# First batch of an FFN up stage: main columns multiplied ahead of the outlier columns

## The diff under test

The first batch is handled apart from the others. As soon as ten steps of VectorE's quantisation are through (the main columns are written then), TensorE turns three blocks into one bank; ScalarE copies them as the high part, TensorE subtracts that from the bank by a product with minus the identity, and ScalarE copies what is left as the low part. The gate's sums then take these three blocks for all pieces; the outliers are turned between the first and second piece, split by ScalarE and VectorE as before, and their 9 products end the sums. The fillers are 24 ahead of the turning in place of 42, and the 14 behind it are gone.

```diff
+                def turn_main():
+                    pe.wait_ge(quantized, MAIN_WRITTEN)      # 10
+                    for k in range(KC - 1):
+                        last = pe.matmul(psA(0)[:, k * P:(k + 1) * P], A[:, 0, k * P:(k + 1) * P], ident[:], start=k == 0,
+                                         stop=k == KC - 2, is_transpose=True)
+                    last.then_inc(S["main_psum"], 1)
+                def subtract_main():
+                    pe.wait_ge(S["main_hi"], 1)
+                    pe.matmul(psA(0)[:, 0:MAIN], minus[:], ATh[:, 0, 0:KC - 1], start=False, stop=True,
+                              skip_group_check=True).then_inc(S["main_rest"], 1)
+                def turn_outliers():
+                    pe.wait_ge(S["a_ready"], 1)
+                    pe.transpose(psA(1)[:, MAIN:D], A[:, 0, MAIN:D], ident[:]).then_inc(S["at_psum"], 1)
+                def first_gate():
+                    pe.wait_ge(S["main_hi"], 1)
+                    pe.wait_ge(S["main_lo"], 1)
+                    for i, (c, n) in enumerate(IC):
+                        for k in range(KC - 1):
+                            mm3(pe, gate[:, c:c + n], ATh[:, 0, k], ATl[:, 0, k], W[0][0][:, k, c:c + n],
+                                W[0][1][:, k, c:c + n], k == 0, False)
+                        if i == 0:
+                            turn_outliers()
+                    pe.wait_ge(S["at_hi"], 1)
+                    pe.wait_ge(S["at_lo"], 2)
+                    for c, n in IC:
+                        k = KC - 1
+                        last = mm3(pe, gate[:, c:c + n], ATh[:, 0, k], ATl[:, 0, k], W[0][0][:, k, c:c + n],
+                                   W[0][1][:, k, c:c + n], False, True)
+                    return last
...
-                keep_clock(pe, up, ident, 42)
-                turn(0, 0)
-                keep_clock(pe, up, ident, 14)
+                keep_clock(pe, up, ident, 24)
+                turn_main()
+                subtract_main()
                 rows_loop(body)(pe)
...
-                hi(0, 0)
+                act.wait_ge(S["main_psum"], 1)
+                act.activation(ATh[:, 0, 0:KC - 1], psA(0)[:, 0:MAIN], ACT.Copy).then_inc(S["main_hi"], 1)
+                act.wait_ge(S["main_rest"], 1)
+                act.activation(ATl[:, 0, 0:KC - 1], psA(0)[:, 0:MAIN], ACT.Copy).then_inc(S["main_lo"], 1)
+                act.wait_ge(S["at_psum"], 1)
+                act.activation(ATh[:, 0, KC - 1], psA(1)[:, MAIN:D], ACT.Copy).then_inc(S["at_hi"], 1)
...
-                lo(0, 0)
+                dve.wait_ge(S["at_hi"], 1)
+                dve.tensor_tensor(ATl[:, 0, KC - 1], psA(1)[:, MAIN:D], ATh[:, 0, KC - 1].bitcast(F32), ALU.subtract)\
+                   .then_inc(S["at_lo"], 1)
```

More of the change, by code:

```diff
@@ L1166, in block_scales, with ffn0_up @@
     link(dve.tensor_scalar(inv, inv, g[:, 1:2], None, ALU.mult))
-def ffn0_up(nc, sem, ps, ident, W, H, hb, rhb, xb, g):
+def ffn0_up(nc, sem, ps, ident, minus, W, H, hb, rhb, xb, g):
     with ExitStack() as here:
@@ L1176, in ffn0_up @@
         T = sb("u_T", [P, I0])
-        names = "max_part max_turned max_whole scale_link a_ready at_psum at_hi at_lo gate_psum up_psum tanh_ready u_ready h_ready hb_ready rhb_ready"
+        names = "max_part max_turned max_whole scale_link a_ready at_psum at_hi at_lo main_psum main_hi main_rest main_lo gate_psum up_psum tanh_ready u_ready h_ready hb_ready rhb_ready"
         S = {n: sem("u_" + n) for n in names.split()}
         psA = lambda u: ps[:, u, :]
+        quantized = sem("u_link")
+        MAIN, MAIN_WRITTEN = D - SELECT, 10
         gate = ps[:, 2:5, :].rearrange("p c n -> p (c n)")
@@ L1200, in body @@
                 def body(pe, b, u, more):
[L1201 to L1205, removed]
+                    if isinstance(b, int) and b == 0:
+                        first_gate().then_inc(S["gate_psum"], 1)
+                    else:
+                        pe.wait_ge(S["at_hi"], b + 1)
+                        pe.wait_ge(S["at_lo"], b + 2)
+                        need(pe, S["u_ready"], b)
+                        product(gate, u, W[0], IC).then_inc(S["gate_psum"], 1)
                     need(pe, S["h_ready"], b)
@@ L1239, in _ @@
             def _(dve):
-                link = Chain(dve, sem("u_link"))
+                link = Chain(dve, quantized)
                 def quantize(b, u):
@@ L1579, in layer0_ffn @@
                 ffn0_gather_x(nc, t, sem, ps, ident, X, mv, rstd, pick, H, xb, g, packed, w_ffn1, w_ffn1_stored)
-            ffn0_up(nc, sem, ps, ident, W, H, hb, rhb, xb, g)
+            ffn0_up(nc, sem, ps, ident, minus, W, H, hb, rhb, xb, g)
         ffn0_down(nc, sem, ps, ident, w_down, X, stats, mv, H, hb, rhb, g, minus)
```

## The computation

```python
def _quant_act(x2d, reorder_index, select_num):
    g = jnp.maximum(jnp.max(jnp.abs(x2d)) / GSCALE_DIV, 1e-08)
    xr = (x2d / g)[:, reorder_index]
    n = xr.shape[1] - select_num
    normal = _fp8_block_qdq(xr[:, :n])
    outl = xr[:, n:]
    q1 = _fp8_block_qdq(outl)
    q2 = _fp8_block_qdq(outl - q1)
    A = jnp.concatenate([normal, q1, q2], axis=1)
    return (A, g)
...
A, g = _quant_act(x2, ri_in, SELECT)          # SELECT = 128, H = 512, I = 1376
gate = A @ Wg.T * g
up = A @ Wu.T * g
h = jax.nn.silu(gate) * up
```

## Where the time went without the edit

| | us |
|---|---|
| median of three runs | 1295.98 |
| lowest, highest | 1294.53, 1296.66 |
| profiled execution, its own time | 1293.31 |
| its span | 1291.5 |
| TensorE matmul busy | 1172.0 (91%) |
| VectorE busy | 931.7 (72%) |
| ScalarE busy | 650.1 (50%) |

### One profiled run, no edit

How to read it: one execution, slowest core, us unless ns; L and a number is a source line. 1 busy time by engine, 2 the same in 40 slices (tenths; PEclk the granted TensorE clock), 3 DMA queues, 4 the chain that set the end, 5 groups by cost and what they waited for, 6 DMA issues and landing times.

```text
span 1291.5 us, 19423 instructions
## 1 busy us (share of the span) xinstructions
PE 1172.0 (91%) x6724; PEld 987.5 (76%) x6724; DVE 931.7 (72%) x1829; ACT 650.1 (50%) x1194; POOL 327.2 (25%) x284
## 2 busy tenths in 40 slices
PE   6699999778889996889779999999999999999987
PEld 6588888666578885667668888888888888888866
DVE  4677775688678886994557777777777777777775
ACT  5477775356411111533346565655656566565641
POOL 2656564676100000000302121121211212121122
PEclk9799999999889998999879999999999999999999
DMA  6000000443000002000301222212212121221202
GB/s 212 1 1 0 0 0 1 133 133 105 35 17 1 0 0 88 1 1 0 111 30 54 58 75 51 82 51 64 69 54 79 51 79 54 61 72 51 66 26 74
DMA packets 42928, 65.76 MB, mean 51 GB/s; under 512 B 14032, under 2 KB 16976, under 8 KB 42848
## 3 DMA queue, kind: packets, MB, share of 16 engines
q1 hardware_dynamic: 40256, 56.27, 14.1%
q0 software_dynamic: 2592, 8.46, 2.3%
HBM read 58.48 MB, written 6.09 MB: 50 GB/s over the span
## 4 chain that ended last, share of the span: by engine, by line
PE 26%; ACT 12%; DVE 9%; issue 4%; DMA 1%; SPq 0%; DVEq 0%
PE ps L33 8%; PE ps L31 8%; PE ps L32 8%; DVE T L2087 3%; DVE Pl L2246 3%; ACT Ph L2054 3%; ACT SW L1983 3%; ACT E L2047 3%; ACT E L2052 3%; PE ps L1860 2%; PE ps L1861 1%; DMA over_sums<-den_row 1%; PE ps L39 0%; DMA stage<-in_Wqkv 0%; DVE E L2234 0%
## 5 line engine op out<-in xcount | busy, mean ns | idle before, releaser
L1983 ACT ACTIVATE SW<-ps 64x512 f32<-64x512 f32 x128 | 75.9, 593 | 89.1 <-DVE T L2087 87.5
L2234 DVE TENSOR_TENSOR E<-E,bias 128x512 f32<-128x512 f32 x64 | 44.3, 693 | 79.0 <-ACT E L2047 79.0
L561 POOL TENSOR_TENSOR PTl<-PT,PTh 128x512 fp32r<-128x512 f32 x64 | 82.5, 1290 | 60.1 <-ACT PTh L489 60.1
L2246 DVE TENSOR_TENSOR Pl<-E,Ph 128x512 fp32r<-128x512 f32 x64 | 44.5, 695 | 65.0 <-ACT Ph L2054 64.8
L2047 ACT ACTIVATE E<-ps 128x512 f32<-128x512 f32 x64 | 38.2, 597 | 99.6 <-PE ps L33 99.5
L31 PE MATMUL ps<-XTh,Wi0h 128*128 128x256 f32 x256 | 73.6, 288 | 0.0
L32 PE MATMUL ps<-XTl,Wi0h 128*128 128x256 f32 x256 | 73.5, 287 | 0.0
L33 PE MATMUL ps<-XTh,Wi0l 128*128 128x256 f32 x256 | 73.5, 287 | 0.0
L33 PE MATMUL ps<-XTh,Wi1l 128*128 128x256 f32 x256 | 72.4, 283 | 0.0
L32 PE MATMUL ps<-XTl,Wi1h 128*128 128x256 f32 x256 | 72.4, 283 | 0.0
L31 PE MATMUL ps<-XTh,Wi1h 128*128 128x256 f32 x256 | 72.3, 283 | 0.0
(11 more groups left out here) (355 smaller groups left out, 4099.0 us busy)
## 6 DMA issues: line engine op xcount, KB each, us to landing
over_sums<-den_row SPq DMA_DIRECT2D x64, 256.0 KB, 3.6
stage<-in_Wqkv SPq DMA_DIRECT2D x30, 384.0 KB, 4.1
stage<-in_Wo SPq DMA_DIRECT2D x28, 256.0 KB, 4.0
ctx_in<-in_ctx SPq DMA_DIRECT2D x8, 256.0 KB, 5.5
X<-in_x SPq DMA_DIRECT2D x1, 2048.0 KB, 11.1
w_down_quantized<-H SPq DMA_DIRECT2D x8, 256.0 KB, 2.0
wdT<-w_down_quantized SPq DMA_DIRECT2D x2, 1024.0 KB, 6.2
out_x<-X SPq DMA_DIRECT2D x8, 256.0 KB, 2.0
```

The source lines that it names most:

```text
L561: pool.tensor_tensor(by_group(PTs[1], g), by_head(PT[:, g % 2]), by_group(PTs[0], g).bitcast(F32), ALU.subtract).then_inc(pt_lo, 1)
L1983: act.activation(SW[to * HF:(to + 1) * HF], psQ(half)[(1 - to) * HF:(2 - to) * HF], ACT.Copy)\
L2234: dve.tensor_tensor(E[:].rearrange("p (j q) -> p j q", j=J1), E[:].rearrange("p (j q) -> p j q", j=J1), bias[:].unsqueeze(1).broadcast_to( ...
L2246: dve.tensor_tensor(Pl[:], E[:], Ph[:].bitcast(F32), ALU.subtract).then_inc(S["p_lo"], 1)
```

## On the chip

Run time stayed within half a per cent, down by 0.24%.

| | before | changed |
|---|---|---|
| median, us | 1294.09 (10 runs) | 1291.22 (10 runs) |
| lowest, highest | 1292.62, 1296.66 | 1288.41, 1293.06 |
| profiled execution, its own time | 1293.31 | 1289.43 |
| its span | 1291.5 | 1287.6 |

The medians differ by 2.9 us. The ratio estimated from all the runs is 0.9976, 95% interval 0.9965 to 0.9987: 0.24% faster. The median of before over ten runs lies 1.9 us under the one over three runs that the prediction started from.

The account below looks back on a forecast made before the run. The prediction took a chain through VectorE, TensorE and ScalarE, not an engine, to bound the kernel there. Its terms, -3.4 + 0.1 + 1.3 = -2.0 us, gave 1294.0 us, range 1291.8 to 1296.7.

Parts of the forecast that it names:

- main mechanism of the prediction: First batch: the main columns leave at 369.73 us without the outliers, so the first product starts 3.4 us earlier.
- new path: Main columns to first product: transposes to 370.4 us, copy 370.9, subtraction 371.5, second copy 372.0, product about 372.1.
- the outliers would not be waited for: In the gate's sums: outliers are needed after 27 of 36 products, well after 373.35 us.
- the broken-up turning: In the gate: turning in separate parts adds 0.1 us, its work otherwise unchanged.
- later batches would follow: Behind the first batch: later batches follow TensorE, so an earlier gate moves everything behind it; no separate size.
- 7 transposes in a microsecond at the lower level: TensorE's rate on the granted clock 0.50 (1.2 GHz), against 12 at the higher level.
- The price of the low clock: In the gate: each microsecond on the lower clock loses 5/12 us.
- The danger: Whole gate on the lower clock: 13.0 us for 7.6, 5.4 lost against 3.3 won, time 1298.1 us; slower 0.06.
- the clock term: In the gate: full clock comes later, some 3 us run on the lower one, losing 1.3 us.

## Afterwards

### Why the prediction was right in direction and missed in size

The main cause of the measured 2.9 us (1294.09 to 1291.22) is that the first batch's gate starts on the main columns instead of waiting for the outliers, with TensorE's clock kept at its higher level through the gate. From the first reduction of the whole maximum to the end of the gate, the kernel before takes 20.98 us and the changed one 17.54 in one trace and 18.06 in another, which is 3.44 and 2.92 less.

The main mechanism of the prediction and its new path held. It put the first product at about 372.1 us, 3.4 us earlier; the first trace has it at 372.05, 3.5 earlier, and the second, counted from the whole maximum, 3.0 earlier. That the outliers would not be waited for, that the broken-up turning would cost 0.1 us (the gate took 7.93 us against 7.82), and that later batches would follow also held: the first and the eighth tanh behind the gate both moved by 3.4 us. With the first product held behind the outliers but the clock kept by fillers in the gaps, the gate ended 1.9 to 2.5 us later than in the changed kernel; that is the worth of overlapping the outliers. About 1.0 us more is the shorter hand-over: after the outliers only one block of 128 columns is left to turn and split.

The step that failed is the clock's: some 3 us of the gate on the lower level, and 1.3 us lost by it. In both traces of the changed kernel the granted clock was 1.00 through the whole gate, so the term measured 0. The prediction had the 24 fillers end near 369 us and TensorE idle for much of 369 to 372, with the clock still low, as in the kernel before it had risen only 5.8 us after the fillers began. These two do not go together. In the trace where the fillers did end near 369 (369.21), the clock had risen after 2.7 us, while they still ran, and they took 4.12 us. In the other it rose after 5.5 us, close to the 5.8; there the 24 fillers took 5.35 us, which, counted from the first filler of the kernel before (365.06 us), would be 370.4, past the end of the main columns at 369.73. They led straight into the turning, and TensorE was at work when the clock rose. In both traces it stayed up over the gaps ahead of the first product.

The prediction's figure of 7 transposes in a microsecond at the lower level hides this length: at 7 a microsecond 24 would take 3.4 us. An instruction that reaches over the edge of a window is counted in both: the one-microsecond windows from 365 to 373 us of the kernel before count 56 instructions, and the fillers are 42.

The Trainium skill, in "TensorE: Matmul & The Clock Gate", section "What's actually happening", says that the array is throttled by default, that activity releases it, and that the point of release varies from run to run. The two traces, with 2.7 and 5.5 us, vary too, and by more than the 0.5 us either way that is given there.

The price of the low clock was near: 5/12, that is 0.42 us per microsecond, against 0.45 in the kernel without any fillers, whose gate had 4.7 us of low clock and took 10.06 us. That is in part luck, as 5/12 comes from the counts 7 and 12, both too high by such double counts (24 slow fillers took 5.35 us, which is 4.5 a microsecond; 14 fast ones behind the turning in the kernel before took 1.69, which is 8.3). Without fillers the whole gain was gone (1294.28 us against 1294.08). The danger was real, then; it did not come about at 24 fillers in the two traces. The fillers by themselves are no gain either: put into the kernel before, they made it 0.29% slower (1297.58 us), and there the clock fell again before the turning.

Without the clock term the forecast would have been -3.3 us, near the 3.44 and 2.92 of the traces, and within the intervals of both timings (2.9 and 4.5 us, the second 1289.69 against 1294.15). The stated time, 1294.0 us, was 2.8 us above the measured 1291.22, and most of that is not the change: it was counted down from a median of three runs, 1295.98, where ten runs have 1294.09, which makes 1.9 us. The other 0.9 us is the change, 2.9 us in place of 2.0. Of the chances, faster by over 0.2% had 0.34 and within 0.2% had 0.60; the measured 0.24% falls to the former, though its interval, 0.13 to 0.35%, holds both. The forecast of 2.0 us is 0.15%; without the 1.3 us it would have been 0.25%.

What stays open is how often the changed kernel's clock rises too late for the gate; two traces do not show it once. Filling its gaps changed nothing that could be measured (1290.20 against 1289.69 us).

### What to carry to other kernels

Where a batch has an early part and a late part, and the sums over both can be taken in either order, start the sums on the early part: the late part's work hides behind them, and what is gained is counted from the start of the first product. When TensorE's idle time is rearranged, price the clock as a term of its own and test it by taking the fillers away and by filling the gaps; here the changed kernel without its fillers reached the gate's end 2.2 to 2.7 us later, about as much as holding the first product behind the outliers cost with the clock kept (1.9 to 2.5 us).

### What the runs showed of the hardware

- The time from the first filler to the full clock differed between two traces of one kernel: 2.7 and 5.5 us, with the same instructions on TensorE. Over the seven traces with fillers it was 2.7 and 2.9 us in two, and 5.5 to 6.0 in five.
- The full clock outlasted the gaps of the changed kernel (about 40% busy from 369 to 372 us, then products), but not those of the kernel with its first product held, where it fell at about 374.1 us, just as the products began. There it stayed down for the first 3.3 us of the products, though they ran without a break.
